# The first stage's result turned on another engine and stored as it comes out; layer norm weights read by rows

### Which function is being tuned?

```
# stage "cond": every sequence has its own expert's weight, 3 <= itok < 8
c = einsum('bsi,boi->bso', x, L0_cond_weight[itok_B_3_7])           # 8 weights of 1024 x 1024
# attention on c, stages Q, K, V and O
qkv = clip(einsum('bsd,ed->bse', c, w_qkv), -8, 8)                  # w_qkv 3072 x 1024
q, k, v = split(qkv, 3)
q = layernorm(q) * q_ln_w + q_ln_b;  k = layernorm(k) * k_ln_w + k_ln_b
p = softmax(causal(q k^T / sqrt(32) + alibi))                       # 32 heads, 64 keys
x1 = x + (p v) @ w_out^T
# then a LoRA layer and a feed-forward layer on x1, stages G and F
out = x1 + ffn(cond2(x1))
```

### What was edited?

VectorE turns the sum of the two halves in squares of 32 by 32 (`turn_c` moves from TensorE, and `copy_c` on ScalarE goes away), into four buffers of `cT_sb` instead of two. A tile turned in that way has its squares turned but not their order, so `cT_d` has the plain layout of 1024 numbers a row, and stages Q, K and V read it with four transfers of squares (`load_squares`, 128 bytes a piece) a tile where one transfer of 4 KB a partition stood. The loads of the first two tiles of stage Q are issued one square row at a step, over the last ten steps (`load_first`). From step 32 on, the low part of every second tile of x is taken on GpSimd. The bank of PSUM that the turned sums had used becomes a fourth bank for turned weights. The four layer norm vectors are loaded by rows of 32 numbers into `ln_raw` and turned by one VectorE instruction, where 16 transfers read them number by number into `ln_cols`.

```diff
@@ names @@
-    cT_d = dram("cT_d", True)
+    cT_d = dram("cT_d", False)
+        ln_raw = sb("ln_raw", [P, 4, KC * NB], F32, cond)
-        cT_sb = sb("cT_sb", [P, 2, OB, P], F32, cond)
+        cT_sb = sb("cT_sb", [P, 4, QO], F32, cond)
-            return (xps[0], xps[1], wps[1])[g % 3]
+            return (xps[0], xps[1], wps[1], wps[0])[g % 4]
@@ SyncE @@
-                        sp.dma_start(ln_cols[a * SQ:(a + 1) * SQ, n, :],
-                                     (q_w, q_b, k_w, k_b)[n].rearrange("(m j) -> j m", j=SQ)).then_inc(cols_in, 16)
+                    sp.dma_start(ln_raw[a * SQ:(a + 1) * SQ, n, :],
+                                 (q_w, q_b, k_w, k_b)[n].rearrange("(m j) -> m j", j=SQ)).then_inc(cols_in, 16)
-                sp.wait_ge(xs_lo_ready, i - 2)
+                sp.wait_ge(xs_lo_ready[1 - i % 2], (i - 3) // 2 + 1)
-                sp.wait_ge(cT_ready[u], c_tiles(i) + 2)
-                sp.dma_start(cT_d[t, :, OB * q:OB * q + OB, :], cT_sb[:, u, :, :]).then_inc(cT_stored[u], 16)
+                sp.wait_ge(c_turned[u], c_tiles(i) + 2)
+                sp.dma_start(cT_d[t, :, QO * q:QO * (q + 1)], cT_sb[:, t % 4, :]).then_inc(cT_stored[t % 4], 16)
-                if i == STEPS - 8:
-                    for w in range(2):
-                        load_act(Q, w, 0, w)
+                if 0 <= i - (STEPS - 10) < 2 * NB:
+                    load_first(*divmod(i - (STEPS - 10), NB))
-                if p == F:
-                    load_squares(act_raw[:, u, :, :].rearrange("p k n -> p (k n)"), turned_tile(tr_d[O], t), act_loaded[u])
+                if p in (Q, K, V, F):
+                    load_squares(act_raw[:, u, :, :].rearrange("p k n -> p (k n)"), turned_tile(act_src[p], t), act_loaded[u])
+            def load_first(t, b):
+                if b == 0:
+                    sp.wait_ge(x_turned, 2 * NT)
+                    sp.wait_ge(cT_stored[t], 16 * (NT // 4 * (QUARTERS - 1) + 1) + 1)
+                dst = act_raw[b * SQ:(b + 1) * SQ, t, :, :].rearrange("i k (a j) -> i k a j", a=NB)
+                sp.dma_start(dst, turned_tile(cT_d, t)[b]).then_inc(act_loaded[t], 16)
@@ TensorE @@
-                if g >= 3:
-                    pe.wait_ge(wc_lo_ready, g - 2)
+                if g >= 4:
+                    pe.wait_ge(wc_lo_ready, g - 3)
-            def turn_c(i):
-                ...
-                for ob in range(OB):
-                    last = nc.tensor.transpose(wps[0][:, u * QO + ob * P:u * QO + (ob + 1) * P], c_sum[:, u, ob * P:(ob + 1) * P], ident[:, :])
-                last.then_inc(c_turned[u], 1)
@@ ScalarE @@
-            def copy_c(i):
-                ...
-                nc.scalar.activation(cT_sb[:, u, :, :].rearrange("p o n -> p (o n)"), wps[0][:, u * QO:(u + 1) * QO], ACT.Copy).then_inc(cT_ready[u], 1)
@@ VectorE @@
             def x_lo(i):
+                if i >= 2 * NT and u:
+                    return
+            def turn_c(i):
+                u = i % 2
+                dve.wait_ge(c_ready[u], c_tiles(i) + 1)
+                r = place(i)[2] % 4
+                dve.wait_ge(cT_stored[r], 16 * (c_tiles(i) // 2) + 1)
+                nc.vector.transpose(cT_sb[:, r, :], c_sum[:, u, :]).then_inc(c_turned[u], 1)
             def step(i):
                 ...
+                if i >= 2 and place(i - 2)[1]:
+                    turn_c(i - 2)
                 for s in range(2):
                     add_halves(i, s)
                 ...
+                if i == 4 * NT:
+                    dve.wait_ge(cols_in, 64 * NB)
+                    nc.vector.transpose(ln_cols[:, :, :].rearrange("p n m -> p (n m)"), ln_raw[:, :, :].rearrange("p n j -> p (n j)")).then_inc(cols_turned, 1)
@@ GpSimd @@
+            def x_lo(i):
+                pool.wait_ge(xs_hi_ready, i + 1)
+                ...
+                nc.gpsimd.tensor_tensor(x_st[:, i % 3, :, :, 1, :], src, x_st[:, i % 3, :, :, 0, :].bitcast(F32), ALU.subtract).then_inc(xs_lo_ready[1], 1)
+            def step(i):
+                if 2 * NT <= i + 2 < STEPS and i % 2:
+                    x_lo(i + 2)
+                add_parts(i)
```

More of the change, by code:

```diff
@@ L63, in adaln_attention_ffn @@
     COLUMN_TILES = {t: n for n, t in enumerate(t for t in range(GT) if t not in ADAPTER_TILES)}
-    assert R2 <= KC * P // 32 and HEADS <= KC * P // 32 and S * 2 == P and FCH * 3 == D + AG and 4 * R2 == P and 2 * MAXR == P and NG == 4
+    assert KC * NB == SQ and R2 <= KC * P // 32 and HEADS <= KC * P // 32 and S * 2 == P and FCH * 3 == D + AG and 4 * R2 == P and 2 * MAXR == P and NG == 4
     assert OB == 2 and E * OB == NT and KC == 2 * HC
@@ L123, in adaln_attention_ffn @@
         x_in = sb("x_in", [P, 3, HC, P], F32, cond)
-        over_act = sb("over_act", [P, 5 * D - 3 * HC * P], F32, cond)
+        over_act = sb("over_act", [P, 3 * D + SQ - 3 * HC * P], F32, cond)
+        c_low = sb("c_low", [S, 2 * QO], F32, cond)
+        over_lo = sb("over_lo", [P, 2 * D - SQ - 2 * QO - 4 * KC * NB], F32, cond)
+        ln_raw = sb("ln_raw", [P, 4, KC * NB], F32, cond)
         x_tr = sb("x_tr", [P, 3, HC, P], F32, cond)
@@ L128, in adaln_attention_ffn @@
         c_sum = sb("c_sum", [P, 2, QO], F32, cond)
-        cT_sb = sb("cT_sb", [P, 2, OB, P], F32, cond)
-        c_low = sb("c_low", [S, 2 * QO], F32, cond)
+        cT_sb = sb("cT_sb", [P, 4, QO], F32, cond)
         cond.close()
@@ L198, in adaln_attention_ffn @@
         ids_packed = sem("ids_packed")
-        ids_in, ident_ready, cols_in, cols_scaled, consts_ready = (
-            sem(n) for n in ("ids_in", "ident_ready", "cols_in", "cols_scaled", "consts_ready"))
+        ids_in, ident_ready, cols_in, cols_turned, cols_scaled, consts_ready = (
+            sem(n) for n in ("ids_in", "ident_ready", "cols_in", "cols_turned", "cols_scaled", "consts_ready"))
         x_loaded, xT_stored, xT_loaded = ([sem(f"{n}{r}") for r in range(3)] for n in ("x_loaded", "xT_stored", "xT_loaded"))
@@ L205, in adaln_attention_ffn @@
         wc_turned, wc_hi_ready, wc_lo_ready = (sem(n) for n in ("wc_turned", "wc_hi_ready", "wc_lo_ready"))
-        xs_hi_ready, xs_lo_ready, cpair_done, c_low_ready, c_summed = (
-            sem(n) for n in ("xs_hi_ready", "xs_lo_ready", "cpair_done", "c_low_ready", "c_summed"))
-        c_ready, c_turned, cT_ready, cT_stored = (sem2(n) for n in ("c_ready", "c_turned", "cT_ready", "cT_stored"))
+        xs_hi_ready, cpair_done, c_low_ready, c_summed = (
+            sem(n) for n in ("xs_hi_ready", "cpair_done", "c_low_ready", "c_summed"))
+        xs_lo_ready, c_ready, c_turned = (sem2(n) for n in ("xs_lo_ready", "c_ready", "c_turned"))
+        cT_stored = [sem(f"cT_stored{r}") for r in range(4)]
         w_loaded = sem("w_loaded")
@@ L233, in adaln_attention_ffn @@
             sem(n) for n in ("ag_done", "ag_ready", "gate_step", "gate_exp", "a_ready", "aT_done", "aT_ready"))
-        from_one_pe = [*turned, *c_turned, *pT_used]
-        from_one_act = [*cT_ready, *tr_ready, *pT_ready]
-        from_one_dve = [*acc_free, scores_biased]
+        from_one_pe = [*turned, *pT_used]
+        from_one_act = [*tr_ready, *pT_ready]
+        from_one_dve = [*acc_free, *c_turned, scores_biased]
         from_one_sp = [*cT_stored, *tr_stored, *out_stored]
@@ L351, in acts_in @@
             adapters = sum(t % 2 == u and t <= last for t in ADAPTER_TILES)
-            return 16 * (uses(p, i) + 1 + (P // RANK - 1) * adapters + ((NB - 1) * (i + 1) if p == F else 0))
+            return 16 * (uses(p, i) + 1 + (P // RANK - 1) * adapters + (NB - 1) * (PAIRS * 3 if p >= O else uses(p, i) + 1)
+                     + ((NB - 1) * (i + 1) if p == F else 0))
         def blocks(p, b):
@@ L384, in load_columns @@
             def load_columns(n):
-                with nc.allow_non_contiguous_dma(reason="layer norm weights by square"):
-                    for a in range(NB):
-                        sp.dma_start(ln_cols[a * SQ:(a + 1) * SQ, n, :],
-                                     (q_w, q_b, k_w, k_b)[n].rearrange("(m j) -> j m", j=SQ)).then_inc(cols_in, 16)
+                for a in range(NB):
+                    sp.dma_start(ln_raw[a * SQ:(a + 1) * SQ, n, :],
+                                 (q_w, q_b, k_w, k_b)[n].rearrange("(m j) -> m j", j=SQ)).then_inc(cols_in, 16)
             def load_squares(dst, rows, loaded):
@@ L471, in load_act @@
                 sp.wait_ge(act_lo_ready[u], uses(p, i))
-                if p == Q and isinstance(t, int) and t < 2:
-                    sp.wait_ge(x_turned, 2 * NT)
-                    sp.wait_ge(cT_stored[u], 16 * (PAIRS * (QUARTERS - 1) + 1) + 1)
                 if p == O:
@@ L644, in _ @@
                 store_c(i)
-            for u in range(2):
-                sp.wait_ge(cT_stored[u], 16 * QUARTERS * PAIRS + 1)
+            for r in range(4):
+                sp.wait_ge(cT_stored[r], 16 * QUARTERS * NT // 4 + 1)
             over_phases(sp, nothing, main, prep, tail, nothing)
@@ L667, in turn_x @@
                 if i >= 2:
```

(40 more changed lines are left out.)

### Where does the old version spend its time?

How to read it: one execution, slowest core, us unless ns; L and a number is a source line. 1 busy time by engine, 2 the same in 40 slices (tenths; PEclk the granted TensorE clock), 3 DMA queues, 4 the chain that set the end, 5 groups by cost and what they waited for, 6 DMA issues and landing times.

```text
span 1619.3 us, 33907 instructions
## 1 busy us (share of the span) xinstructions
PE 1576.5 (97%) x11562; PEld 1394.4 (86%) x11562; DVE 1043.6 (64%) x1810; ACT 570.0 (35%) x1005; POOL 386.0 (24%) x266
## 2 busy tenths in 40 slices
PE   7999799999999999999999999999999999999998
PEld 6999799998777778777888888878888999999998
DVE  6878688885988988898777778653333332333333
ACT  5766577764111111111555555531111112111110
POOL 0020212213221542121333343321222222111110
PEclk9999899999999999999999999999999999999999
DMA  8886776764344344444766655456555555455542
GB/s 288 256 294 222 170 235 221 236 211 137 98 124 130 91 123 111 130 104 120 153 127 126 125 117 118 106 160 178 168 168 138 116 150 97 99 127 127 115 118 82
DMA packets 495106, 243.50 MB, mean 150 GB/s; under 512 B 415260, under 2 KB 431644, under 8 KB 494500
## 3 DMA queue, kind: packets, MB, share of 16 engines
q1 hardware_dynamic: 495012, 242.22, 56.8%
HBM read 178.95 MB, written 63.20 MB: 150 GB/s over the span
## 4 chain that ended last, share of the span: by engine, by line
PE 88%; DVE 3%; DMA 3%; SPq 2%; issue 2%; ACT 1%; POOL 0%; DVEq 0%; ACTq 0%
PE acc L825 56%; PE acc L701 13%; PE wps L825 7%; PE xps L810 2%; PE xps L918 2%; PE xps L799 2%; PE xps L680 2%; DMA cT_d<-cT_sb 1%; SPq L388 1%; DMA x_in<-in_x 1%; PE wps L680 1%; PE acc L898 1%; DVE tr_sb L1318 1%; PE wps L690 1%; PE xps L671 1%
## 5 line engine op out<-in xcount | busy, mean ns | idle before, releaser
L825 PE MATMUL acc<-w_hi,act_hi 128*128 128x512 f32 (+2 forms) x1280 | 497.5, 389 | 9.6 <-DVE nat L1293 5.2
L825 PE MATMUL acc<-w_hi,act_lo 128*128 128x512 f32 (+2 forms) x1280 | 491.8, 384 | 0.0
L825 PE MATMUL acc<-w_lo,act_hi 128*128 128x512 f32 (+2 forms) x1280 | 490.5, 383 | 0.0
L1487 POOL TENSOR_TENSOR act_lo<-act_raw,act_hi 128x1024 fp32r<-128x1024 f32 x91 | 230.3, 2531 | 688.4 <-ACT act_hi L1008 688.4
L701 PE MATMUL acc<-wc,x_st 128*128 x2048 | 308.3, 297 | 1.8 <-DVE wc L1158 1.1
L825 PEld LDWEIGHTS acc<-w_hi,act_hi 128*128 128x128 f32 x1280 | 240.8, 188 | 64.6 <-DVE nat L1293 9.0
L825 PEld LDWEIGHTS acc<-w_hi,act_lo 128*128 128x128 f32 x1280 | 240.9, 188 | 46.4
L825 PEld LDWEIGHTS acc<-w_lo,act_hi 128*128 128x128 f32 x1280 | 241.0, 188 | 43.6
L701 PEld LDWEIGHTS acc<-wc,x_st 128*128 128x128 f32 x2048 | 268.7, 190 | 8.2 <-issue 3.9
L1481 POOL TENSOR_TENSOR c_sum<-c_sum,c_part 128x256 f32<-128x256 f32 x64 | 64.6, 1009 | 320.3 <-DVE c_sum L1187 320.3
L1318 DVE TENSOR_TENSOR tr_sb<-tr_sb,ln_cols 128x1024 f32<-128x1024 f32 x64 | 128.8, 2013 | 2.2
(11 more groups left out here) (151 smaller groups left out, 2239.7 us busy)
## 6 DMA issues: line engine op xcount, KB each, us to landing
wc_raw<-in_L_cond_weight SPq DMA_DIRECT2D x128, 256.0 KB, 4.3
x_tr<-xT_d SPq DMA_DIRECT2D x96, 256.0 KB, 3.6
act_raw<-cT_d SPq DMA_DIRECT2D x48, 512.0 KB, 4.0
gl_st<-g_d SPq DMA_DIRECT2D x64, 136.5 KB, 2.7
x_in<-in_x SPq DMA_DIRECT2D x32, 256.0 KB, 4.4
xT_d<-x_tr SPq DMA_DIRECT2D x32, 256.0 KB, 3.7
cT_d<-cT_sb SPq DMA_DIRECT2D x64, 128.0 KB, 3.7
w_raw<-in_L_attn_w_qkv SPq DMA_DIRECT2D x64, 128.0 KB
```

The costliest lines, as they stand in the source:

```text
L825: last = nc.tensor.matmul(dst, a[:, u, k, :], w[:, k, cols], start=(k == 0 and n == 0), stop=(close and k == KC - 1 and n == 2))
L1487: nc.gpsimd.tensor_tensor(act_lo[:, u, :, :], act_raw[:, u, :, :], act_hi[:, u, :, :].bitcast(F32), ALU.subtract).then_inc(act_lo_ready[u], 1)
```

### How long did it take before?

| what | value |
| --- | --- |
| median of 3 executions | 1622.51 us (1622.36 to 1628.0) |
| the profiled execution's own time | 1621.11 us |
| its span | 1619.3 us |
| granted clock of TensorE, mean | 0.996 |
| TensorE busy with matmuls | 1576.5 us, 97% |
| VectorE, ScalarE, GpSimd busy | 1043.6, 570.0, 386.0 us |
| chain of work that ended last | TensorE 88%, VectorE 3%, transfers 3%, SyncE 2% |
| `turn_c` on TensorE (L690) | 128 transposes, 276 ns mean |
| `cT_sb` copies on ScalarE (L943) | 64, 384 ns mean, 21.5 us idle before them for stores of `cT_sb` |
| x_lo on VectorE (L1170), 128x512 | 96, 708 ns mean |
| GpSimd's 128x1024 subtraction in later stages (L1487) | 91, 2531 ns mean |
| VectorE busy from 200 to 300 us | 82.48 us |
| share of the transfer engines, 393 to 600 us (stage Q) | 0.43 |
| share of the transfer engines, 840 to 900 us (stage V) | 0.56 |

### What was predicted before the run?

TensorE, busy for 97% of the span, was taken to set the pace nearly everywhere. The terms summed as 1622.5 - 11 - 8 - 4 + 1 = 1600.5 us; predicted 1600 us, 8 in 10 between 1586 and 1612.

### Faster or slower?

The edit saved 0.81% of the run time.

| kernel | median | range | ratio to the kernel before, 95% interval |
| --- | --- | --- | --- |
| before | 1624.24 us (5 executions) | 1622.36 to 1628.0 | |
| changed | 1612.26 us (5 executions) | 1607.88 to 1616.67 | 0.9919, 0.9903 to 0.9935 |

The change makes the kernel 0.8% faster. The profiled execution of the changed kernel took 1612.62 us (span 1610.8 us); the one of before, 1621.11 us (span 1619.3 us), was among the fastest of its kernel. So the two traces differ by 8.5 us, the medians by 12.0 us.

The account below looks back on a forecast made before the run.

Parts of the forecast that it names:

- largest term: First stage, between first and second stretch of 40 matmuls: stall behind 16 column transfers goes, by rows and four buffers; 11 us.
- both smaller gains: 8 us from 64 first-stage steps without transposes on TensorE; 4 us for last quarter, wait before stage Q and lighter VectorE.
- the one loss: Stages Q to V read 4096 pieces of 128 bytes a tile, loaded two tiles ahead; charged 1 us.
- 11 us back from the column transfers and the wait behind them: First stage: TensorE idles 7.07 us behind SyncE's queue; loads by rows and four buffers issue quickly, 11 us back.
- 0.13 us in each of 64 steps of a second half, 8 us, as the transposes leave TensorE: First stage, second halves: steps fall from 2.67 us towards the first halves' 2.54 us without transposes; 8 us gained.
- 4 us more for the last quarter, the wait before stage Q and a lighter VectorE: End of first stage and wait before stage Q, with VectorE lighter by GpSimd's help: 4 us allowed.
- Reading 4096 pieces of 128 bytes a tile costs 1 us in all, since loads are two tiles ahead: Stages Q to V: pieces take 4.6 us in a tile of 12 to 16 us, loaded ahead; only 1 us charged.
- the way to the other side: Stage V: pieces queue with q and k, 16 tiles wait about 3 us each, 48 us back: 1648 us; slower: 0.04.

### Why was the prediction right in direction and too low in time?

The main cause of the measured outcome is the layer norm loads: in the kernel before with them alone changed, the stretch around them fell from 95.24 to 84.57 us and the kernel took 0.9930 of its time (1616.15 against 1626.0 us); in the changed kernel with them alone put back, the stretch rose by 10.5 us and the kernel took 1621.47 us. So this one part alone has a ratio of 0.9930 where the whole change has 0.9919; what the other parts gain is for the most part given back. What keeps the change from being worth more is a loss at the start of stage V, 5.5 us between the two traces, of which 5.1 came back when the tiles were read in one transfer of whole rows. The prediction forecast 22 us less, from 1622.5 to 1600.5 us; the measured ratio makes 13 us of them, 1609.4 us. Its direction was right, and its largest term in mechanism and size; both smaller gains were put too high, and the one loss too low.

- **11 us back from the column transfers and the wait behind them.** Right, in mechanism and size: 10.7 us alone. Part of it is the clock: before, it was granted at 0.78 from 180 to 200 us, behind TensorE's pause, which is 4.4 us; in the changed kernel it stayed at 1.00 there. The four buffers, which the prediction named beside the rows, are not what helped: with them and the old transfers the stall stayed, under another name.
- **0.13 us in each of 64 steps of a second half, 8 us, as the transposes leave TensorE.** The mechanism was half right, and the size was off. A step did go from 2.67 to 2.51 us in the middle of the stage. But with the transposes on VectorE and no low parts of x given to GpSimd a step stayed at 2.65 us, since VectorE's own work was then 2.67 us a step (0.70 for a low part of x, twice 0.42 for sums, 0.69 for weights, 0.44 for the transpose); it took GpSimd's share of the subtractions to let the steps get shorter. And it was not 64 steps: the middle quarter gained 2.1 us, the one with the layer norm loads about 1.7 (84.57 with the new loads alone, 82.85 changed), the first quarter nothing (155.44 against 154.75 us), the last 0.6. That makes 4.4 us. In the first quarter the chain of waits runs through loads of x; in the last it runs through two more, of 5.5 and 5.9 us. Only the second of them (350.05) stands among the squares of stage Q's first tiles, of which the first is issued at 347.15. The kernel before with only the layer norm loads changed waits at the same two places, 5.4 and 7.5 us for stores of the turned sum. So the first wait is not due to the squares; for the second it was not tried.
- **4 us more for the last quarter, the wait before stage Q and a lighter VectorE.** About 1.1 us came, at the start of stage Q, where two transposes no longer stand between its products. The lighter VectorE is already in the steps above.
- **Reading 4096 pieces of 128 bytes a tile costs 1 us in all, since loads are two tiles ahead.** This is the step that failed. For 15 of stage V's 16 tiles it was right: from the second tile of stage V to the end the traces agree within 0.1 us, at a share of 0.68 for the transfer engines where it had been 0.59 (790 to 1020 us). The first tile is another matter: SyncE issues its q and k, in program order, only behind the last store of stage K (738.24), nothing of them is ahead, and the next tile's square transfers stand before them in the one queue. Whether they could be read earlier, before that store, was not tried. They took 3.21 us to issue where one took 0.43, TensorE lost 2.4 us, and 3.4 more to the lower clock after it. The same four transfers in 4 KB pieces gave 2.3 us back, one transfer 5.1. The prediction had this place's mechanism as the way to the other side, yet spread over all tiles, where it doesn't bite.
- A term that the prediction did not have: the clock after the pauses of about 2 us at the starts of stages Q and K. A fall there costs 1.6 to 1.7 us. The kernel before has one, at stage K, and takes 320.63 us from the long run of stage Q to the end of stage K; the changed kernel has both and takes 322.17 us. These 1.5 us are not the price of the small reads: the kernel before with only the layer norm loads changed has both falls as well (322.22 us), and the changed kernel with the old layer norm loads, which reads in small pieces, has only one (320.64 us). Why the clock falls after one such pause and not after another stays open; in a comparison of two kernels it is luck.

On the layer norm loads the Trainium skill says, in DMA: Bandwidth & Descriptors, section Rules for kernel authors, that a pattern whose last dimension isn't contiguous becomes one descriptor an element and should be rearranged; this case's traces agree: for 16 transfers of 1024 numbers each the kernel before has 16866 packets under 512 bytes from 160 to 190 us, the changed one 1216. Four of them, 4 KB each, took SyncE 3.5 to 5.9 us number by number, and 1.8 to 2.0 us in rows of 32 numbers.

### What carries over to other kernels?

Look in the one queue that issues the transfers, not only at the wait that the profile names: a small, badly shaped load cost 10.7 us because loads and stores of the main loop stood behind it, and with more buffers the same stall came back under another name. When work leaves the engine at the limit, add up the work of the engine that takes it over: the step got shorter only when that one was relieved as well. A load that is hidden in the steady run of a stage still counts in full where the stage begins, and there a pause of TensorE can be paid a second time by its clock.

### What did the runs show of the hardware?

- A pause of TensorE of some 2.4 us was followed by 6 us at or near the lower clock and part of two more, which cost more (3.4 us) than the pause; with a pause of 1.6 us there the clock cost 1.7 us, and with 0.65 us it stayed whole. The length alone does not decide: in the kernel before, a pause of 2.3 us at the start of stage Q had no fall behind it, and one of 2.0 us at the start of stage K did. The Trainium skill, TensorE: Matmul & The Clock Gate, section Why this matters for your kernels, says that an idle gap between bursts of matmuls can put the engine back to the lower clock; the traces agree that it can.
- At the start of stage V, the issue on SyncE's queue of a transfer to be read as squares (128 KB) took about 0.8 us, of 128 KB in 4 KB pieces about 0.54 us, and of 512 KB in 4 KB pieces 0.43 us: there the number of transfers cost more than their bytes. The Trainium skill, DMA: Bandwidth & Descriptors, section Issuing engines are not separate DMA queues, calls the time that a sequencer needs to initiate a transfer usually small beside the transfer itself. One issue was small here too, 0.8 us against 3.2 us to landing; but three more of them with whole rows were worth 2.8 us of a stage's start (59.46 against 56.65 us), 0.9 us of pause and 1.7 us of the clock after it.
- GpSimd takes 1.29 us for a subtraction of 128x512 that VectorE does in 0.70 us. VectorE's took 0.708 us on average while GpSimd did every second one, and 0.704 us in the kernel where GpSimd did none (200 to 320 us).
